# A Mamba-2 and mixture-of-experts layer: four decay scans of the next batch done at the end of a batch

### What is the reference?

```python
def step(h, inp):
    dt_t, x_t, B_t, C_t = inp
    dA = jnp.exp(dt_t * A)
    h = h * dA[:, :, None, None] + dt_t[:, :, None, None] * x_t[..., None] * B_t[:, None, None, :]
    y = jnp.einsum('bhpn,bn->bhp', h, C_t)
    return (h, y)
```

### What does the change do?

`decay` takes the batch as an argument. A batch's heads 0 to 3 are scanned at the end of the batch before: head 0 after the sums of squares, head 1 after h1, heads 2 and 3 after the layer norm of a later batch and before the logits. Batch 0 has its heads 0 and 1 scanned ahead of its body. The multiplications by G stay in the body.

```diff
+        BEFORE = (2, RING, RING, RING)
...
+            def decay(b, hd):
+                if hd % (NH // 2) == 0:
+                    ve.wait_ge(s[f"dab{hd // (NH // 2)}_ready"], 16 * (b + 1))
+                if b or hd >= RING:
+                    ve.wait_ge(s["y_ps"], NH * b + hd - RING + 1)
+                f = dab[:, hd * SEQ:(hd + 1) * SEQ]
+                to = L[:, hd % RING, :]
+                ve.tensor_tensor_scan(to[:, 0:SEQ], f, eye[:], 0.0, ALU.mult, ALU.add)
+                ve.tensor_tensor_scan(to[:, SEQ:SB], f[:, P:SEQ], ident, 0.0, ALU.mult, ALU.add)\
+                    .then_inc(s["L_ready"], 1)
...
-                for hd in range(NH):
-                    decay(hd)
-                    if hd == 0:
-                        ve.wait_ge(s["G_ps"], b + 1)
-                    else:
-                        times_G(hd - 1)
+                ve.wait_ge(s["G_ps"], b + 1)
+                for hd in range(BEFORE[b] - 1):
+                    times_G(hd)
+                for hd in range(BEFORE[b], NH):
+                    decay(b, hd)
+                    times_G(hd - 1)
...
                 if not last:
+                    decay(i, 0)
                     ffn_norm(b)
...
+                if not last:
+                    decay(i, 1)
                 if ahead:
                     ln_apply(i + 1, False)
+                if not last:
+                    decay(i, 2)
+                    decay(i, 3)
...
+            for hd in range(BEFORE[0]):
+                decay(0, hd)
             for b in range(LASTB - 1):
                 body(b, False, True)
```

More of the change, by code:

```diff
@@ L1402, in body @@
                                      ALU.mult).then_inc(s["xdt_ready"], 1)
[L1405 to L1414, removed]
                 def times_G(hd):
```

### What did one profiled run look like?

The page is one execution under the profiler, slowest core; times in us unless marked ns, Lnnn a source line. Parts: engine busy times, 40 slices in busy tenths (PEclk is TensorE's granted clock), DMA queues, the critical chain, the costliest instruction groups (busy, mean ns, idle before and its releaser), DMA issues.

```text
span 322.7 us, 5045 instructions
## 1 busy us (share of the span) xinstructions
PE 279.9 (87%) x1758; PEld 246.1 (76%) x1758; DVE 246.5 (76%) x603; ACT 149.9 (46%) x283; POOL 150.0 (46%) x181
## 2 busy tenths in 40 slices
PE   0999889999899979995676569999999999999980
PEld 0888668876688857884454449999999999999970
DVE  3367973969668796678998977999899797978810
ACT  1664346254373362656015514655555565656300
POOL 5335260150573425648113386345586373833452
PEclk9999999999999999999699578999999999999996
DMA  7958702000050000601000020467566665743132
GB/s 220 368 199 333 320 1 109 25 0 0 0 165 33 0 0 1 195 0 66 2 0 0 33 75 9 171 172 219 183 195 195 194 169 168 185 150 39 16 39 23
DMA packets 14038, 34.45 MB, mean 107 GB/s; under 512 B 1664, under 2 KB 9664, under 8 KB 11968
## 3 DMA queue, kind: packets, MB, share of 16 engines
q1 hardware_dynamic: 10176, 29.41, 25.4%
q0 software_dynamic: 3712, 4.72, 9.1%
q10 hardware_dynamic: 128, 0.03, 0.1%
HBM read 28.89 MB, written 5.28 MB: 106 GB/s over the span
## 4 chain that ended last, share of the span: by engine, by line
PE 60%; DVE 25%; POOL 3%; ACT 3%; issue 3%; DMA 3%; ACTq 1%; POOLq 0%; DVEq 0%
PE bank L828 30%; PE bank L1111 13%; DVE dense L1412 5%; PE bank L930 4%; DVE dense L1413 3%; DVE dense L1419 3%; PE bank L946 2%; PE bank L993 2%; POOL out L557 2%; DVE w_lo L1322 2%; DVE dense L1279 2%; PE bank L1088 2%; DVE dense L1399 1%; PE bank L1163 1%; PE bank L1141 1%
## 5 line engine op out<-in xcount | busy, mean ns | idle before, releaser
L557 POOL DMA_INDIRECT out<-eo,slot x24 | 36.9, 1537 | 43.3 <-DVE eo L1567 35.1
L782 ACT ACTIVATE hs_all<-bank 128x288 f32<-128x288 f32 x64 | 26.3, 411 | 33.2 <-PE bank L828 29.0
L828 PE MATMUL bank<-xT_hi,w_hi 128*128 128x288 f32 x122 | 37.1, 304 | 0.1
L828 PE MATMUL bank<-xT_hi,w_lo 128*128 128x288 f32 x122 | 36.4, 298 | 0.0
L547 POOL DMA_INDIRECT xg<-xf_s,slot x24 | 28.4, 1183 | 16.3 <-issue 6.6
L930 PE MATMUL bank<-keep 128*128 128x256 f32 x128 | 36.0, 420 | 0.0
L828 PE MATMUL bank<-xT_lo,w_hi 128*128 128x288 f32 x122 | 35.9, 295 | 0.0
L1111 PE MATMUL bank<-hs_hi_all,w_hi 128*128 128x288 f32 x112 | 34.6, 309 | 0.0
L828 PE MATMUL bank<-xhT,dense 128*128 128x256 f32 x144 | 34.5, 400 | 0.0
L1111 PE MATMUL bank<-hs_hi_all,w_lo 128*128 128x288 f32 x112 | 33.1, 295 | 0.0
L1111 PE MATMUL bank<-hs_lo_all,w_hi 128*128 128x288 f32 x112 | 33.0, 295 | 0.0
(11 more groups left out here) (232 smaller groups left out, 659.3 us busy)
## 6 DMA issues: line engine op xcount, KB each, us to landing
wraw<-in_w SPq DMA_DIRECT2D x16, 1024.0 KB, 5.6
dense<-da_s SPq DMA_DIRECT2D x8, 512.0 KB, 4.6
dense<-in_in_projT SPq DMA_DIRECT2D x1, 1160.0 KB, 6.4
keep<-in_up SPq DMA_DIRECT2D x1, 1024.0 KB, 8.6
keep<-in_down SPq DMA_DIRECT2D x1, 1024.0 KB, 11.5
xf_s<-xf SPq DMA_DIRECT2D x4, 256.0 KB, 2.1
out<-shn SPq DMA_DIRECT2D x4, 256.0 KB, 2.2
x<-in_x SPq DMA_DIRECT2D x2, 256.0 KB, 5.8
```

The costliest lines, as they stand in the source:

```text
L557: gp.indirect_dma_start(out, bass.IndirectOffsetOnAxis(ap=rows_of(t, c), axis=0), eo[0:SUBS[c], t % 2, c, :], None, compute_op=ALU.add)\
L782: act.activation(hs[:, f, 0:n], pH[f % 3][:, 0:n], ACT.Silu).then_inc(s["hs_ready"], 1)
L828: ins = pe.matmul(out_, l, r, start=(n == 0), stop=(n == len(pairs) - 1))
```

### What were the times without the change?

| | before |
|---|---|
| median time, 3 runs | 325.79 us (323.11 to 326.14) |
| profiled execution, its own time | 324.51 us |
| its span | 322.7 us |
| TensorE (PE) busy | 279.9 us, 87% |
| VectorE (DVE) busy | 246.5 us, 76% |
| ScalarE (ACT) busy | 149.9 us, 46% |
| GpSimd (POOL) busy | 150.0 us, 46% |
| mean granted TensorE clock | 0.953 of full |
| chain that ended last | PE 60%, DVE 25%, POOL 3%, ACT 3% |
| in it, `decay` (L1412, L1413) and `times_G` (L1419) | 5%, 3%, 3% of the span |

### What did the forecast say?

VectorE was taken to bound the stretch in which a batch's eight heads are worked off. Batches 1 and 2 losing 0.9 us each, less 0.6 and 0.1 gained, made 1.1 us lost: 326.9 us, range 323.3 to 329.6.

### Faster or slower?

Run time went up by 1.0%.

The changed kernel took 329.9 us (median of 20 executions, 325.24 to 334.15), the kernel before 324.53 us beside it (20 executions, 322.19 to 327.07). The ratio is 1.0102 with a 95% interval of 1.007 to 1.0135: slower, by about 1%.

What follows compares the result with a forecast made beforehand.

Steps and rivals of the forecast that it cites:

- its sign: Whole kernel: a loss of 1.1 us was forecast; within 1% had a chance of 0.68.
- The sum: Whole kernel: 2 x 0.9 - 0.6 - 0.1 = 1.1 us lost, giving 326.9 us.
- slower by over 1%: Whole kernel: the outcome of a slowdown above 1%, given a chance of 0.19.
- the price of a seam: Batches 1 and 2: late logits delay the first pair 0.6 to 1.7 us; each loses 0.3 to 1.4, 0.9 taken.
- The order of the mechanism: Ahead of the first pair: first decay delays h1 about 0.8 us; logits come 1.2 to 2.5 us later, scans slow beside GpSimd.
- The gain that was denied: First to third pair, batch 1: fifth decay still waits for the first pair's slot; at best 0.3 us shorter.
- Batch 3: Last batch: escapes the slow scans, but its first pair also waits for GpSimd's later squares; about 0.6 us gained.
- Batch 0: First batch: only the order changes; 0.1 us gained.
- The rival forecast: Batches 1 to 3: early decays fit idle time, logits not late; 321.0 us; faster by over 1% had 0.13.

### Why was the prediction right in its sign and too small in its size?

Two terms are used below. The seam is the stretch between the heads of one batch and those of the next; "ssq" is VectorE's instruction, behind the last of a batch's sums of squares, with which it begins.

**The main cause.** Of batches 1 and 2, two of the four early scans stand in VectorE's queue ahead of the gate's logits, and TensorE may not transpose the next x into the logits' bank before VectorE has taken them out. With that one wait removed (logits in spare columns of another bank, all else as changed) the kernel took 325.43 us, 1.0023 of the kernel before, against 332.5 us and 1.0202 for the changed one beside it. The same move of the logits in the kernel before brought nothing (1.0026). The cost has two parts. The gap of 1.73 us at each of two seams is one; 0.76 us of it would be there for another reason, as without it TensorE waits that long for dt times x a little later. The other is TensorE's clock: behind the gap the granted clock fell to a mean of 0.59 over 4.14 us, and eight matmuls took 3.64 us in place of 1.99. Filling the gap with useless matmuls kept the clock at 1.00 and brought the first pair of heads from 16.0 to 17.4 us behind ssq to 14.5. Both profiled executions of the changed kernel took long (332.52 and 331.54 us). The mean granted clocks of its executions near 325 us, 0.956 to 0.961, suggest that the clock mostly stayed up there, but no trace shows it.

**The sum.** 1.1 us of loss was forecast, 326.9 us. The ratio of 1.0102 makes it 3.3 us, 329.1 us from the time before that the forecast started from; the median of all executions, 329.9 us, lies just over the range's end of 329.6. So the range held by 0.5 us at best, and "slower by over 1%", which had a chance of 0.19, is what the ratio's middle says, though its interval begins at 0.7%. What failed is the size of one term, the price of a seam: 0.9 us each was taken, within 0.3 to 1.4. In the profiled execution the seam to batch 1 cost 4.05 - 0.25 = 3.8 us and the one to batch 2 5.13 - 0.26 = 4.9 us (the later first pair, less what was won from there to the third pair). The clock is not all of that. With the gap filled and the clock at 1.00, each seam still cost 2.1 us (from ssq to ssq, against the kernel before), above the upper bound of 1.4.

**Split of a seam** (ssq to the first pair of heads, 12.2 us before). Each row is the difference between the variant named in it and that of the row above:

| step | us at a seam |
|---|---|
| first decay and norm ahead of h1 (only decays 0, 1 early: 12.7) | 0.5 |
| decays 2, 3 delay dt times x (all four early, no wait for the logits: 13.5) | 0.9 |
| TensorE waits for the logits (wait filled with matmuls: 14.5) | 1.0 |
| lowered clock behind the wait (changed: 16.0 to 17.4) | 1.5 to 2.8 |

**The order of the mechanism was right.** It was said that the early decays delay h1 and the logits, that the scans beside GpSimd's squares are slow, and that TensorE would start the first pair later. All three are in the trace. The logits were to come 1.2 to 2.5 us later and came 3.2 us later (9.77 us behind ssq against 6.58). One part of that was not foreseen: the norm of the feed-forward branch (`shn`), behind the first decay, now meets GpSimd's first square, and took 1.43 us in place of 0.73.

**The clock had no term.** TensorE's wait was priced as time only. The profile before had the warning: at batch 3, where TensorE waits 6.09 us, the four matmuls behind it took 1.12 us, against 0.65 us in batch 1.

Of the clock gate the Trainium skill says, in "TensorE: Matmul & The Clock Gate", What's actually happening: "the default state is throttled, and activity releases the throttle." By that rule a wait ahead of dense work can cost more than its length; the trace agrees, with 0.59 behind a gap of 1.73 us and 1.00 where the gap was filled. Not every wait did: with decays 2 and 3 behind the logits, TensorE waited 1.42 us for h1 and 1.41 us for dt times x at one seam, and the clock stayed at 1.00.

**The gain that was denied did stay out.** It was said that the fifth decay would still start right behind the first pair, because that pair frees its slot of the ring, and that from there to the third pair at best 0.3 us are won: 0.25 us were. VectorE, four heads ahead, waited 4.19 us for that slot. The ring is not the only reason, though. The product with G of head 3 needed no slot and could have filled that wait; the change left it behind the fifth decay, where it held up the sixth decay by 0.45 us (80.04 to 80.49 us), and TensorE still waited 1.15 us ahead of the third pair. Moved forward it might win up to about 0.45 us a batch, an estimate from this trace; no run tried it.

**Batch 3** was to gain 0.6 us, since its first pair also waits for GpSimd's squares. They did become what it waits for (4.68 us), but ssq to the first pair won only 0.20 us, and to the third pair 0.28 us were lost; between the two pairs the granted clock was 0.70 (after) and 0.75 (before). From that ssq to the end of the span it was 183.1 us against 182.7, so nothing was gained.

**Batch 0** was to gain 0.1 us. Its two decays filled a wait of 1.58 us that VectorE had before dt times x, and from the layer norm there to ssq the changed kernel took 34.49 us against 35.89. But the kernel before with only the logits' bank changed, and so the old order, took 34.89 us, so how much of the 1.4 us is the change's stays open.

**The rival forecast**, that idle time would swallow the scans and 321.0 us result, failed: VectorE's idle time at the seam was slack that kept the logits punctual.

### What carries over to other kernels?

Before work is moved into an engine's idle time, list every instruction behind it that another engine is gated by, and ask for each whether it still arrives in time; here there were three (h1, the logits, dt times x), and leaving one for another only changed the name of the wait. A ring of buffers limits what working ahead can give: the first new slot came free only behind the consumer's first step, and four heads done early shortened the stretch by 0.25 us. What needs no slot belongs ahead of the instruction that waits for one. Price a new gap in TensorE by its length and by the slow matmuls behind it, and where executions of one kernel begin to scatter with the granted clock, look for such a gap.

### What did the runs show of the hardware?

A gap of 1.73 us, the second of a seam after the wait for h1, was enough to bring the granted clock down behind it, in all four seams that were profiled with it (0.80 to 0.89 from ssq to the first pair). Length alone doesn't decide it: with the gap filled, the wait for h1 was 1.93 us long at the seam to batch 1 and the clock stayed at 1.00 up to the first pair. Nor are two waits always enough: those of 1.42 and 1.41 us at one seam, 7.3 us apart, left it at 1.00, where the changed kernel's two (1.50 and 1.73 us at the seam to batch 1) were 5.0 us apart. What it hangs on was not tested.

Three VectorE instructions slowed down beside GpSimd's squares, and a fourth did not:

| VectorE instruction | apart from the squares | beside them |
|---|---|---|
| scan, 256 steps, two inputs in SBUF | 0.66 to 0.69 us | 1.46 us |
| norm (`shn`), two instructions, one large input in SBUF | 0.73 us | 1.43 us |
| layer norm (`h`), two instructions, one large input in SBUF | 0.62 us | 1.27 us |
| dt times x, two instructions, large input in PSUM | 1.25 us | 1.29 us |

The extra time is not a fixed factor: with decays 2 and 3 behind the logits, a scan of 256 steps beside the same squares took 0.79 us and the one of 128 steps behind it 1.19, against 0.39 apart. GpSimd lost as well: its two squares took 2.42 us in place of 2.04.

The Trainium skill states in "GPSIMD Engine Reference", 1. Specifications, that its SBUF interfaces are shared with VectorE, with contention for instructions in a 2-port mode or with two inputs in SBUF. By that rule the scan is slowed and dt times x, with its large input in PSUM, is not; these traces agree. The two norms fit the rule if they run in a 2-port mode, which no run here shows.
